# Two quarters of scaled products in one accumulating DMA, and programs without a loop, in a two-layer interaction network

## The edit

- One accumulating DMA of GpSimd now halves the scaled products of two values of d (1 MB read) instead of one (512 KB). It is issued in quarter 8 for d 0 and 1, and in quarter 0 of the next step for d 2 and 3; before, there was one in each of quarters 4, 8, 12 and 0.
- The additions of what is left stand in quarter 14 (d 0) and in quarters 0, 6 and 9 of the next step (d 1, 2, 3); before, in quarter 12 and in 0, 4 and 8 of the next step. The second semaphore of the pair now counts the second fold of a step rather than odd d.
- GpSimd's, ScalarE's and VectorE's programs are written out for all steps, without the loop. TensorE's program still has its loop.

```diff
--- before.py
+++ after.py
@@ -48,7 +48,7 @@
 PE_AT = {"pairs_2": (12, 13, 14, 15, 15)}
 ACT_AT = {"cur_1": 1, "cur_high_1": 2, "pair_high_2": (6, 9), "fifth_high_4": 7, "rows_4": 12, "base_3": 14}
 DVE_AT = {"halve": (8, 1), "join": 5, "sum": 14, "multiply_2": (3, 4, 6, 7), "turn_4": 13, "first_turn_4": 15}
-POOL_AT = {"sum": 0, "cur_low_1": 3, "pair_low_2": (7, 10), "cur_sum_1": 14, "gather": (2, 6, 10, 13),
+POOL_AT = {"fold": (0, 8), "sum": {14: (0, 0), 0: (-1, 1), 6: (-1, 2), 9: (-1, 3)}, "cur_low_1": 3, "pair_low_2": (7, 10), "cur_sum_1": 14, "gather": (2, 6, 10, 13),
            "fold2": 1, "fifth_4": 1, "fifth_low_4": 11, "fold1_1": 15}
 TURNED = 3 * F
 HALF_F = F // 2
@@ -145,7 +145,7 @@
         cur_hi_ready, cur_lo_ready = sem("cur_hi_ready"), sem("cur_lo_ready")
         u_scaled_made, u_chained_made = sem("u_scaled_made"), sem("u_chained_made")
         group_scaled, scaled_summed = sem("group_scaled"), sem("scaled_summed")
-        folded_in = [sem("folded_in_even"), sem("folded_in_odd")]
+        folded_in = [sem("folded_in_first"), sem("folded_in_second")]
         chained, chains_halved = sem("chained"), sem("chains_halved")
         out2_made, out2_summed = sem("out2_made"), sem("out2_summed")
         rows_turned, feat2_ready = sem("rows_turned"), sem("feat2_ready")
@@ -297,13 +297,14 @@
 
             def fold_scaled(k, d):
 
-                pool.dma_start(scaled[:, d, 0:2, :], scaled[:, d, 2:4, :], accum_op=ALU.add
-                               ).then_inc(folded_in[d % 2], 16)
+                pool.dma_start(scaled[:, d:d + 2, 0:2, :].rearrange("p a g n -> p a (g n)"),
+                               scaled[:, d:d + 2, 2:4, :].rearrange("p a g n -> p a (g n)"), accum_op=ALU.add
+                               ).then_inc(folded_in[d // 2], 16)
 
             def sum_scaled(k, d):
 
                 n = DQ * k + d
-                pool.wait_ge(folded_in[d % 2], 16 * (2 * k + d // 2 + 1))
+                pool.wait_ge(folded_in[d // 2], 16 * (k + 1))
                 wait_count(pool, chained, 4 * GROUPS * (n - 4) + GROUP)
                 pool.tensor_tensor(scaled_sum[:, d, :], scaled[:, d, 0, :], scaled[:, d, 1, :], ALU.add
                                    ).then_inc(scaled_summed, 1)
@@ -321,16 +322,15 @@
                     pool.wait_ge(ids_in, 16)
                     take_ids(t, parity)
                 for q in range(QUARTERS):
-                    if q % GROUPS == POOL_AT["sum"]:
-                        d = q // GROUPS - 1
-                        k = i if d >= 0 else i - 1
-                        ahead = 0 if d >= 0 else -1
+                    if q in POOL_AT["fold"]:
+                        ahead, d = (-1, 2) if q == 0 else (0, 0)
                         if has(i, inner, ahead):
-                            pool.wait_ge(group_scaled, GROUPS * (DQ * k + d % DQ + 1))
-                        if has(i, inner, 0 if d >= 2 else -1):
-                            sum_scaled(i if d >= 2 else i - 1, (d - 2) % DQ)
+                            pool.wait_ge(group_scaled, GROUPS * (DQ * (i + ahead) + d + 2))
+                            fold_scaled(i + ahead, d)
+                    if q in POOL_AT["sum"]:
+                        ahead, d = POOL_AT["sum"][q]
                         if has(i, inner, ahead):
-                            fold_scaled(k, d % DQ)
+                            sum_scaled(i + ahead, d)
                     for g in range(2):
                         if q == POOL_AT["pair_low_2"][g]:
                             pair_low(i, inner, g)
@@ -364,7 +364,8 @@
                         if POOL_AT["gather"][n] == q and fetch:
                             gather(4 * group + n, parity)
 
-            run_steps(pool, step, 16, 16, 48)
+            for i in range(-4, BLOCKS + 2):
+                step(i, i, False)
 
 
         @block.scalar
@@ -441,7 +442,8 @@
                     if q == ACT_AT["pair_high_2"][1]:
                         pair_high(i, inner, 1)
 
-            run_steps(act, step, 16, 16, 48)
+            for i in range(-4, BLOCKS + 2):
+                step(i, i, False)
 
             act.wait_ge(rows_turned, 1)
             act.activation(feat2[:, 0:COLS], bank[:, FEATURES[0], :], ACT.Copy).then_inc(feat2_ready, 1)
@@ -588,7 +590,8 @@
                     if q == DVE_AT["sum"]:
                         sum_layer2(i, r, inner)
 
-            run_steps(dve, step, 16, 16, 48)
+            for i in range(-4, BLOCKS + 2):
+                step(i, i, False)
 
             dve.wait_ge(bias_in, 48)
             for n in range(4):
```

## The program it belongs to

```python
# e: (1024, 32, 32), rows of 32 tables gathered by ids; filter_0: 32*32 x 128, filter_1: 32*128 x 128
def cin(e, filters):
    x0 = prev = e
    outs = []
    for W in filters:
        z = jnp.einsum('bhd,bmd->bhmd', x0, prev)
        b, h, m, d = z.shape
        z = z.reshape(b, h * m, d)
        cur = jax.nn.relu(jnp.einsum('bpd,pn->bnd', z, W[0]))
        prev = cur
        outs.append(cur)
    return jnp.sum(jnp.concatenate(outs, axis=1), axis=-1)
h = jnp.concatenate([cin(e, (filter_0, filter_1)), dense_ctx], axis=1)
h = jnp.maximum(h @ W_top1 + b_top1, 0.0)
h = jnp.maximum(h @ W_top2 + b_top2, 0.0)
y = h @ W_top3
```

## The kernel as it stood

| | |
|---|---|
| time, median of 3 | 1723.8 us (1723.42 to 1725.71) |
| the profiled execution | 1724.73 us, span 1722.9 us |
| TensorE (PE) matmul busy | 1636.7 us (95%) |
| VectorE (DVE) busy | 1486.5 us (86%) |
| ScalarE (ACT) busy | 1360.8 us (79%) |
| GpSimd (POOL) busy | 1331.3 us (77%) |
| chain of waits | PE 93%, POOL 2%, ACT 1%, issue 1%, DVE 1% |
| granted TensorE clock, mean | 0.998 |

### Profiler output for the unedited kernel

The page is one execution under the profiler, slowest core; times in us unless marked ns, Lnnn a source line. Parts: engine busy times, 40 slices in busy tenths (PEclk is TensorE's granted clock), DMA queues, the critical chain, the costliest instruction groups (busy, mean ns, idle before and its releaser), DMA issues.

```text
span 1722.9 us, 32782 instructions
## 1 busy us (share of the span) xinstructions
PE 1636.7 (95%) x7080; PEld 1326.6 (77%) x7080; DVE 1486.5 (86%) x4689; ACT 1360.8 (79%) x4502; POOL 1331.3 (77%) x1072
## 2 busy tenths in 40 slices
PE   0299999999999999999999999999999999999998
PEld 0168888888888888888878888888888888888863
DVE  1249999999999999999989999999999989888874
ACT  1198888888888888888878888888888888888850
POOL 7678888888878988889878888889888866566530
PEclk9999999999999999999999999999999999999999
DMA  3467677776776677667766776676777667766430
GB/s 106 129 148 163 133 164 160 165 156 141 158 165 151 141 164 165 147 149 160 160 134 155 163 158 141 155 165 131 165 160 165 153 139 157 162 147 139 88 72 0
DMA packets 131701, 248.76 MB, mean 144 GB/s; under 512 B 24129, under 2 KB 53057, under 8 KB 131426
## 3 DMA queue, kind: packets, MB, share of 16 engines
q0 software_dynamic: 45056, 138.44, 44.2%
q1 hardware_dynamic: 86498, 109.02, 20.5%
HBM read 100.57 MB, written 12.59 MB: 66 GB/s over the span
## 4 chain that ended last, share of the span: by engine, by line
PE 93%; POOL 2%; ACT 1%; issue 1%; DVE 1%; DMA 1%; SPq 0%; DVEq 0%; ACTq 0%
PE bank L611 30%; PE bank L612 30%; PE bank L613 30%; POOL rows L240 2%; ACT work L405 1%; PE bank L631 1%; PE bank L687 1%; DVE chain L528 0%; PE bank L679 0%; PE bank L677 0%; PE bank L678 0%; POOL pair_lo L252 0%; DMA base<-turned 0%; PE bank L695 0%; ACT pair_hi L384 0%
## 5 line engine op out<-in xcount | busy, mean ns | idle before, releaser
L405 ACT ACTIVATE work<-bank,x_rows 128x128 f32<-128x128 f32 x4096 | 1154.2, 394 | 235.7 <-PE bank L613 231.4
L528 DVE SCALAR_TENSOR_TENSOR chain<-bank,x_rows,chain 128x128 f32<-128x128 f32 x3072 | 846.9, 341 | 71.7 <-PE bank L613 64.3
L611 PE MATMUL bank<-w_h,cur_h 128*128 128x512 f32 x2048 | 800.0, 391 | 6.1 <-DVE chain L528 2.8
L612 PE MATMUL bank<-w_h,cur_l 128*128 128x512 f32 x2048 | 796.9, 389 | 0.0
L613 PE MATMUL bank<-w_l,cur_h 128*128 128x512 f32 x2048 | 796.9, 389 | 0.0
L611 PEld LDWEIGHTS bank<-w_h,cur_h 128*128 128x128 f32 x2048 | 384.3, 188 | 98.2 <-ACT work L405 8.3
L613 PEld LDWEIGHTS bank<-w_l,cur_h 128*128 128x128 f32 x2048 | 384.4, 188 | 80.1
L612 PEld LDWEIGHTS bank<-w_h,cur_l 128*128 128x128 f32 x2048 | 384.4, 188 | 78.7
L308 POOL TENSOR_TENSOR scaled_sum<-work 128x512 f32<-128x512 f32 x256 | 339.1, 1325 | 73.4 <-ACT work L405 64.2
L252 POOL TENSOR_TENSOR pair_lo<-pair_z,pair_hi 128x1024 fp32r<-128x1024 f32 x128 | 325.0, 2540 | 79.7 <-DVE chain L528 41.4
L528 DVE SCALAR_TENSOR_TENSOR chain<-bank,x_rows,scaled_sum 128x128 f32<-128x128 f32 x1024 | 286.5, 341 | 70.8 <-PE bank L613 69.9
(11 more groups left out here) (57 smaller groups left out, 598.1 us busy)
## 6 DMA issues: line engine op xcount, KB each, us to landing
work<-work POOLq DMA_DIRECT2D x256, 512.0 KB, 5.0
rot<-turned SPq DMA_DIRECT2D x256, 256.0 KB, 4.7
base<-turned SPq DMA_DIRECT2D x64, 256.0 KB, 4.8
turned<-columns SPq DMA_DIRECT2D x256, 32.0 KB
last_hl<-turned SPq DMA_DIRECT2D x128, 64.0 KB, 4.4
rows<-tbl,ids_now POOLq DMA_INDIRECT x256
turned<-columns SPq DMA_DIRECT2D x256, 16.0 KB
work<-w SPq DMA_DIRECT2D x1, 2048.0 KB, 10.8
```

Of the source, the lines that this page charges most:

```text
L405: mul = act.activation(scaled[:, d, g, N * j:N * j + N], bank[:, U_SCALED[q], N * j:N * j + N], ACT.Copy, scale=x_rows[:, r % 8, f, d:d + 1])
L528: dve.scalar_tensor_tensor(chain[:, d, j, :], bank[:, U_CHAINED[GROUPS * d + g], N * j:N * j + N], x_rows[:, slot % 8, GROUP * (GROUPS + g ...
L611: pe.matmul(acc, wh, hi, start=start, stop=False)
L612: pe.matmul(acc, wl, hi, start=False, stop=False)
```

## Timing with the edit

The kernel now needs 14.8% more time.

| | before | after |
|---|---|---|
| time, median | 1724.4 us | 1981.1 us (1973.7 to 1985.8) |
| ratio | 1 | 1.148, interval 1.144 to 1.153 |
| span of the profiled execution | 1722.9 us | 1983.3 us |
| TensorE matmul busy | 1636.7 us (95%) | 1725.7 us (87%) |
| VectorE busy | 1486.5 us (86%) | 1678.1 us (85%) |

A forecast was written before the change was run, and what follows sets the result against it. TensorE was taken to bound the kernel, with GpSimd not a limit; only the loop's hole counted, the rest 0 us: 1723.8 - 2.7 = 1721.1 us, range 1719.6 to 1728 us.

The forecast's parts named there:

- everything but the loop: Half as many fold issues save at most 120 us of GpSimd, which isn't waited for, so 0 us.
- the sum: The whole forecast: 1723.8 - 2.7 = 1721.1 us, 0.16% less.
- The loop's jump back: At 850 to 900 us, where 16-step programs jump back, TensorE loses 12 matmuls; without the loop, -2.7 us.
- TensorE sets the end: In undisturbed stretches TensorE starts 222 matmuls in 50 us, 0.225 us each, 100% busy, and bounds the kernel.
- The landing of the large fold: A 1 MB fold by GpSimd lands after 5 + 3 = 8 us, just enough before its sums are needed.
- The margin for the second fold of a step: Quarter 0 to 6 gives about 8.2 us, and another 2.7 before VectorE asks for that sum.
- The stated way to the other side: Second fold meets `rot` reads, lands after 10 us or more, ScalarE and VectorE wait: 31 us, 1752 us; slower 0.22.

The follow-up runs named there:

- run 1656: Not a follow-up run: VectorE's running sum `run<-out,run`, 1656 ns in the mean with small folds and the halving after quarter 12; that kernel took 1733.2 us.

## Review

### Why the prediction was wrong

**The main cause, which the prediction left out.** The prediction put everything but the loop at 0 us: GpSimd, which carries the folds and the additions, was "not a limit by itself", so the additions' new places had no term. At these places one addition stands directly ahead of `pair_lo` (GpSimd's subtraction of two SBUF tensors) in quarters 9 and 10, just when VectorE comes to its halving of the chains (`halves`, an addition of two SBUF tensors after quarter 8). VectorE's addition is then held up until both of GpSimd's instructions are through: about 4.5 us instead of 0.68 us in 29 of 64 steps, and 279.8 instead of 87.5 us over all halvings. TensorE can't fill its banks meanwhile; its waits for VectorE's chains went from 2.8 to 172.0 us. With the additions moved and nothing of the large DMA, the kernel took 1990.1 us (one execution), against 1721.5 us with the additions where they were; and moving only VectorE's halving from quarter 8 to quarter 12 brought that kernel to 1733.2 us. The Trainium skill ("SBUF — State Buffer", section "Who interferes with whom") says that a VectorE instruction with two SBUF inputs contends with a GpSimd instruction that reads SBUF, and that one with at most one SBUF input, outside the 2-port modes, doesn't. The traces agree: 0.68 us became up to 4.8 us for `halves`, while the chain operation with a PSUM input stayed at 341 ns.

**The clock, which was not in the sum either.** Of the 260 us by which the span grew, TensorE's idle time makes 171 (257.6 instead of 86.2 us not busy) and its busy time 89 (1725.7 instead of 1636.7). The mean granted clock fell from 0.998 to 0.962; over the spans that is about 72 us of full speed lost (an estimate: 0.038 x 1983.3 - 0.002 x 1722.9), so the clock can account for most of the 89. In one step, 1.5 us behind a wait of 3.8 us, matmuls start 0.43 us apart instead of 0.227 for some 3.4 us, at the level of 1.2 GHz. Such a wait so costs more than 3.8 us. With the halving after quarter 12 in the changed kernel the waits were down to 13.7 us and the clock was back at 0.996.

**The loop's jump back costs 2.7 us: right.** The forecast was that a hole of 12 matmuls between 850 and 900 us would go with the loop. With only the loop taken out of the three programs the kernel took 1721.5 us against 1724.4, 2.9 us less, and the stretch had its 222 matmuls. The Trainium skill ("Runtime: NRT & Kernel Launch", section "Instruction fetch mechanics") says that a taken branch to a target that isn't held makes the engine wait for its instructions; the "issue" of 2.26 and 1.60 us in the chain before, and its absence without the loop, agree with that.

**TensorE sets the end: right for the kernel before, wrong for the changed one.** The chain of waits was PE 93% before. After the change it is PE 51% and DVE 35%, with `halves` alone at 12%.

**The landing of the large fold, "just enough": its size was nearly right, the margin wrong.** It was put at 8 us and was 8.6. The margin for the second fold of a step, from quarter 0 to 6, was put at 8.2 us. But GpSimd doesn't keep to an even pace of quarters: in the kernel with large folds and the halving after quarter 12 it came to that addition about 5.5 us after it had begun to issue the fold, and waited 3.5 us (medians of the middle steps); in all 120 additions waited 304.3 us for folds. GpSimd also works in order, so an addition that waits holds up all that stands behind it, and ScalarE waited 171.7 us for the sums. With the halving out of the way, large folds took 1785.5 us and small ones 1733.2: 52 us, of which the prediction had none. In the changed kernel this cost is hidden, since there large folds don't do worse than small ones (1981.1 and 1990.1 us).

**The stated way to the other side** was that the second fold meets the reads of `rot` (256 KB transfers for the pair products), lands after 10 us or more and its sum comes late, for 1752 us. The two do slow each other: the transfers into `rot` landed after 7.8 us in the median instead of 4.7, and 4.8 with the additions moved and small folds. The folds landed after 8.6 us in the median and 11.1 at most. The late sums are real, as the 52 us show, but they aren't what made the kernel slow, and the range of 1719.6 to 1728 us had no room for either cause.

**What stays open.** The kernel with small folds and the later halving is still 12 us slower than the one with its additions at the old places (1733.2 and 1721.5 us). Its VectorE additions meet GpSimd's a little more often (`halves` 933 ns in the mean and `run` 1656 ns, against 685 and 1334 with the additions at the old places); that this is all of the 12 us wasn't tried. Why VectorE's addition gets in during one of GpSimd's DMA issues and not during another isn't shown either.

### What to carry to other kernels

An engine with idle time isn't free to work at any time: when two engines can hold each other up, look at what each of them does at that moment, and move an instruction only with the timeline of both at hand. On the page such a meeting shows as a larger mean duration of an instruction that the change never touched, so compare the means of all groups before reading the waits. And count a landing against the first thing in the program that waits for it, since everything behind it in that engine's order waits as well.

### What the runs showed of the hardware that was not expected

- A VectorE addition of two SBUF tensors doesn't only wait for the GpSimd instruction that runs: it was held up over an addition and the `pair_lo` behind it (4.53 us for 0.68 us of work), and in the kernel with one addition put ahead of the large fold over `pair_lo`, addition, the fold's issue and `pair_lo` (6.88 us). In the kernel before it ran in 0.68 us while GpSimd issued a fold.
- A small gap lets it in. In the kernel with the additions moved and small folds, `pair_lo`'s record mostly started 0.37 us before the addition's ended, and the halving took 3.5 to 3.9 us; in seven steps it started only at the addition's end, and the halving took 1.48 to 1.56 us.
- GpSimd's own additions lose next to nothing in such meetings in the changed kernel. Directly behind a large fold they show 1.86 us beside a VectorE instruction with two SBUF inputs and 1.83 us without one; elsewhere 1.34 and 1.31 us. The longer records start while the fold's issue is still shown.
- An accumulating DMA of 1 MB isn't twice one of 512 KB: 1.31 us to issue against 0.94, and 8.6 us to landing against 5.0. It delays others, though: the transfers of 256 KB into `rot` landed after 7.8 us instead of 4.7, and after 4.2 and 4.8 us in the two kernels with moved additions and small folds.
